# An attention and expert kernel on one core: block attention's q and k from the product of their weights, the layer norm's variance spread by the mean matmul, reciprocals and roots on ScalarE

## The chip, the cores and the metric

The kernel runs on one core of one Trainium2 chip. The metric is the device time of one execution in microseconds (us). A core has five engines with a queue of instructions each: TensorE (PE; its weight loads are PEld in the profile), VectorE (DVE), ScalarE (ACT), GpSimd (POOL) and SyncE (SP, which here only issues transfers). Each works through its queue in order, and an instruction waits for semaphores that other engines raise.

## What is computed

The input is 8 images of 256 channels and 32x32 positions (1024 tokens). Layer 0 is a group norm, full attention with 8 heads of 32 channels, a diffusion of the values over the grid and a projection. Layer 1 follows, on tokens:

```python
t = _to_tokens(x)
t = t + _L1_attn_ref(_ln_t(t), Wq, bq, Wk, bk, Wv, bv)
t = t + _L1_ffn_ref(_ln_t(t), ...)
```

`_ln_t` is a layer norm over the 256 channels, `(v - m) / sqrt(s + eps)`. `_L1_attn_ref` is attention in which a token sees itself and 3 neighbours on each side:

```python
Q = x @ Wq.T + bq
K = x @ Wk.T + bk
V = x @ Wv.T + bv
scores = jnp.einsum('bnd,bnwd->bnw', Q, Kw) / scale      # Kw: the 7 keys around a token
scores = jnp.where(valid[None], scores, -inf)
probs = jax.nn.softmax(scores, axis=-1)
return jnp.einsum('bnw,bnwd->bnd', probs, Vw)
```

`_L1_ffn_ref` runs all 8 experts (three 256x256 matmuls each) on every token and mixes them by a gate.

## The kernel before

Channels lie on partitions, in two tiles of 128 (`CT`), and tokens in the free dimension, in two halves of 512. Matmuls of layer 0 and of the experts split their operands into a high and a low float32r part; those of the block attention and the layer norm are plain float32, which the profile shows as two records for each matmul.

**The loop over images.** `attention_phase` treats an image b in 64 units (4 pairs of heads, 16 units each). In a unit, PE computes scores of one tile of keys for two heads (`scores`, L888), ACT their `exps` (L1130) and, two units at a time, PE sums values and denominators (`attend`, L867). Between these, PE computes scores by rows for the next heads (`row_scores`, L837), whose maxima DVE takes (`row_max`, L1311) before those heads start; a table says how many row tiles stand in each unit, 0 to 2. The same units of image b also carry the projections of image b + 1 and, as `post`, layer 1's attention of image b - 1. So image 7's `post` runs after the loop, alone on the engines; there ACT and POOL also split the experts' weights (`weights_hi`, `expert_w_lo`). Then the gate is computed (L1050) and `expert_phase` follows, which the change does not touch.

**The order of `post`** is written out in two tables. `post_stages` gives each stage's unit in the loop on each engine, `last_post_stages` its step for image 7. A layer norm is: `mean` (PE multiplies by a matrix of 1/256, so every partition gets the mean), `deviation` (DVE), `square` (ACT), then `sum_squares` (POOL adds the two channel tiles), `variance` (PE: eight one-column matmuls, one for each 128 tokens; DVE adds eps), `layer_norm_power` (POOL: power of -0.5, then a diagonal matrix from it), `spread` (PE: a matrix of ones times the diagonals, so that each partition gets each token's factor) and `normed` (DVE multiplies). There are two norms (`ln` 0 and 1) for each image.

**A block.** The window attention runs in 9 blocks of 114 tokens (112 in the last), with 120 keys. On PE: `window_project_k` and `window_project_q` (L981, four matmuls each), `window_project_v` (L1002), `window_scores` (L1010), `window_turn` (a transpose, L1018), `window_values` (L1026). ACT adds the biases to k and q (four activations, L1185), copies v, does the softmax's exp and normalizes, and copies the transpose (L1212). DVE adds the mask, takes the maximum and the reciprocal, and adds the result to `x2`. All these use two PSUM banks (6 and 7, `Q`), in the order that the tables give.

**The heads' denominators.** `drain_attended` (ACT, L1117 and L1118) copies denominators and values out of PSUM, `invert_sums` (DVE, L1333) takes the reciprocal of 128 partitions by 512 in four pieces in four consecutive units, and `mix_on` (POOL, for an image's last half DVE) multiplies. This happens four times for an image: three times within the loop's units, and once at its end, after the last `attend`.

**The front.** A first block loads and splits the weights; the next block begins for every engine when all engines have ended it. In the front, PE computes one bias (L419), DVE splits weights, POOL makes constants, ACT has nothing.

## Time and the profile before

| | us |
|---|---|
| median of 3 runs (3144.93 to 3153.43) | 3148.15 |
| the profiled execution | 3153.49 |
| its span, from the first instruction to the last | 3151.9 |

| engine | busy us | share of the span |
|---|---|---|
| PE | 2940.3 | 93% |
| DVE | 1838.8 | 58% |
| ACT | 1581.6 | 50% |
| POOL | 476.4 | 15% |

The mean granted clock of TensorE is 0.969. A share is a mean over the front, the loop over images, the last image's `post` and the experts, which have different limits. Matmuls are pipelined and their ends are modelled: groups of them overlap, and a busy PE can contain short waits.

### The profile page before, as it was taken

The page shows a single profiled execution, that of the slowest core. Times are in us where ns is not written, and L with a number is a line of the kernel's source. Part 1 is how long each engine was busy: PE and PEld are TensorE (multiplying, and loading weights), DVE is VectorE, ACT ScalarE, POOL GpSimd, SP SyncE. Part 2 cuts the span into 40 slices and gives each one's busy share as a digit, 9 for nine tenths or more (in the row PEclk, how much of TensorE's full clock was granted, in tenths as well). Part 3 has the DMA queues.
Part 4 walks back from the last instruction along what each step waited for, and adds up shares of the span by engine and source line. Part 5 has one row for each costly group of instructions (what it writes and reads, how often), then busy time and mean ns, then how long its engine had stood idle before and what let it go on. Part 6 is the DMA issues. An engine that isn't in the chain of part 4 may idle for free. (4 is left out here: it accounts for less than half of the span.)

```text
span 3151.9 us, 43262 instructions
## 1 busy us (share of the span) xinstructions
PE 2940.3 (93%) x15220; PEld 1949.0 (62%) x15220; DVE 1838.8 (58%) x3276; ACT 1581.6 (50%) x2876; POOL 476.4 (15%) x334
## 2 busy tenths in 40 slices
PE   4899999999999999999999997789999999999998
PEld 3434555555555555455455554568888888888887
DVE  3564565565565565565565553246666666666666
ACT  1444554554554554554554453335555555555554
POOL 3121222222222222222222102400000000000000
PEclk9998999999999999999999998869999999999999
DMA  3112114114114114113113113110000000000000
GB/s 104 34 21 68 21 21 108 21 21 108 21 21 108 21 21 108 21 25 105 21 25 91 21 21 94 67 42 21 34 7 33 13 33 33 7 33 18 28 20 13
DMA packets 40202, 130.63 MB, mean 41 GB/s; under 512 B 6728, under 2 KB 16080, under 8 KB 34768
## 3 DMA queue, kind: packets, MB, share of 16 engines
q1 hardware_dynamic: 35808, 112.59, 13.2%
q0 software_dynamic: 4208, 15.73, 1.9%
q8 instruction: 96, 1.57, 0.2%
q14 instruction: 90, 0.74, 0.1%
HBM read 43.89 MB, written 33.55 MB: 25 GB/s over the span
## 5 line engine op out<-in xcount | busy, mean ns | idle before, releaser
L1311 DVE TENSOR_REDUCE row_max<-bank 128x1 f32<-128x512 f32 x1024 | 658.3, 685 | 493.5 <-PE bank L837 492.3
L1130 ACT ACTIVATE prob<-bank 128x512 f32<-128x512 f32 x1024 | 557.2, 597 | 436.3 <-PE bank L888 433.4
L867 PE MATMUL bank<-prob,v 128*32 128x512 f32 x2048 | 512.9, 623 | 0.0
L867 PE MATMUL bank<-prob,ones 128*32 128x512 f32 x2048 | 512.2, 623 | 0.0
L837 PE MATMUL bank<-stack 96*128 96x512 f32 x1024 | 418.4, 462 | 73.7 <-DVE row_max L1311 29.7
L888 PE MATMUL bank<-stack 98*128 98x512 f32 x1024 | 398.5, 460 | 16.6 <-ACT prob L1130 11.5
L837 PEld LDWEIGHTS bank<-stack 96*128 96x128 f32 x1024 | 177.0, 191 | 352.4 <-DVE row_max L1311 167.1
L1770 ACT ACTIVATE z<-z,norm_shift,norm_scale 128x512 f32<-128x512 f32 x256 | 199.2, 778 | 259.1 <-DVE h_lo L1814 259.1
L1759 ACT ACTIVATE z<-z,norm_shift,norm_scale 128x512 f32<-128x512 f32 x256 | 198.9, 777 | 224.7 <-DVE h_lo L1801 166.0
L1801 DVE TENSOR_TENSOR h_lo<-z,h_hi 128x512 fp32r<-128x512 f32 x256 | 176.7, 690 | 225.6 <-ACT h_hi L1761 225.5
L888 PEld LDWEIGHTS bank<-stack 98*128 98x128 f32 x1024 | 186.6, 193 | 114.2 <-ACT prob L1130 54.4
L867 PEld LDWEIGHTS bank<-prob,v 128*32 128x32 f32 x2048 | 99.6, 112 | 236.9 <-issue 209.9
L1810 DVE TENSOR_TENSOR z<-z,gate 128x512 f32<-128x512 f32 x256 | 177.4, 693 | 117.0 <-ACT z L1770 117.0
L1691 PE MATMUL z<-x_hi,expert_w_hi 128*128 128x512 f32 x512 | 200.4, 391 | 3.4 <-DVE x_lo L1796 3.3
L1691 PE MATMUL sum<-h_hi,expert_w_hi 128*128 128x512 f32 x512 | 199.4, 389 | 2.7 <-DVE h_lo L1814 2.6
L1691 PE MATMUL z<-x_hi,expert_w_lo 128*128 128x512 f32 x512 | 200.1, 391 | 0.0
L1691 PE MATMUL z<-x_lo,expert_w_hi 128*128 128x512 f32 x512 | 200.0, 391 | 0.0
L1691 PE MATMUL sum<-h_lo,expert_w_hi 128*128 128x512 f32 x512 | 199.2, 389 | 0.0
L1691 PE MATMUL sum<-h_hi,expert_w_lo 128*128 128x512 f32 x512 | 199.2, 389 | 0.0
L1691 PE MATMUL z<-h_lo,expert_w_hi 128*128 128x512 f32 x512 | 199.2, 389 | 0.0
L1691 PE MATMUL z<-h_hi,expert_w_hi 128*128 128x512 f32 x512 | 199.2, 389 | 0.0
L1691 PE MATMUL z<-h_hi,expert_w_lo 128*128 128x512 f32 x512 | 199.2, 389 | 0.0
(198 smaller groups left out, 4871.1 us busy)
## 6 DMA issues: line engine op xcount, KB each, us to landing
stack<-qk_parts SPq DMA_DIRECT2D x192, 256.0 KB, 4.9
xin<-x SPq DMA_DIRECT2D x8, 1024.0 KB, 5.7
x<-x SPq DMA_DIRECT2D x8, 1024.0 KB, 4.9
tokens_after_attention<-x SPq DMA_DIRECT2D x8, 1024.0 KB, 3.9
tokens_normed<-xn_padded SPq DMA_DIRECT2D x8, 1024.0 KB, 8.1
x_normed<-tokens_normed SPq DMA_DIRECT2D x8, 1024.0 KB, 4.8
tokens<-tokens_after_attention SPq DMA_DIRECT2D x8, 1024.0 KB, 4.8
out<-tokens POOLq DMA_DIRECT2D x16, 512.0 KB, 3.2
```

The lines of the kernel that those rows point to most:

```text
L837: pe.matmul(M[half].tile[:, :], stack[s][0:SHIFT, 0, t * P:(t + 1) * P], stack[s][0:SHIFT, 1, half * HALF:(half + 1) * HALF], start=True, ...
L867: last = pe.matmul(O[half][col:col + HD, :], ones[:, 0:HD] if i else v[:, t, h * HD:(h + 1) * HD], prob[:, u % 4, ab, :], start=t == 0, st ...
L888: pe.matmul(T[ab].tile[:, :], stack[s][0:STACK, 1, t * P:(t + 1) * P], stack[s][0:STACK, 0, half * HALF:(half + 1) * HALF], start=True, st ...
L1130: act.activation(prob[:, u % 4, ab, :], T[ab].tile[:, :], ACT.Exp, scale=HEAD_SCALE)\
L1311: dve.tensor_reduce(mx[:, h % 2, t, half:half + 1], M[half].tile[:, :], AXX, ALU.max)\
L1691: last = pe.matmul(tile[:, :], w[:, e, which, k, o], r[:, k], start=start and k == 0 and j == 0, stop=stop and k == CT - 1 and j == 2)
L1759: act.activation(z1[:, :], Z1[m][:, :], ACT.Relu, scale=scale[:, 0, e, m:m + 1], bias=shift[:, 0, e, m:m + 1]).then_inc(z1_made, 1)
L1770: act.activation(z2[:, :], Z2[m][:, :], ACT.Relu, scale=scale[:, 1, e, m:m + 1], bias=shift[:, 1, e, m:m + 1]).then_inc(z2_made, 1)
L1801: dve.tensor_tensor(h1l[:, step % 2, m], z1[:, :], h1h[:, step % 2, m].bitcast(F32), ALU.subtract)\
L1810: dve.tensor_tensor(z2[:, :], z2[:, :], gate[:, e, tokens_of(half)], ALU.mult).then_inc(h2_gated, 1)
```

## The change

Scores need only q·k. With qᵀk = xᵀ(Wqᵀ Wk)x + terms of the biases, one projection by the product of the weights takes the place of two: `wqk` is made in the front, one activation of each channel tile adds its bias (`yb`), and the other terms of the biases go into an extra column of the v projection (`C + 1` columns), which the mask instruction adds, and into the mask itself. All 120 tokens of a block with its margin get scores, so the mask is centred and tiles have 120 rows where they had 114. The layer norm's variance is the mean matmul over the squares of both channel tiles, so every partition has it; ACT forms its power of -0.5 as exp(-0.5 ln(v + eps)), and DVE multiplies. The denominators' reciprocal is exp(-ln d): ACT's copy out of PSUM becomes Ln, and an Exp of 128 partitions follows for each quad's half. POOL's part of the norm and DVE's reciprocals of 128x128 go. In the loop, stages of `post` keep their distances; the projection has one unit where it had two, and the norm's units move by one.

```diff
-LAST_NORM_AT = 7 + 5 * NBLK + 3
+FIRST_BLOCK_AT = 8
+BLOCK_STEP = 5
+LAST_NORM_AT = FIRST_BLOCK_AT + BLOCK_STEP * (NBLK - 1) + 6
...
-RECIP_AT = {UNITS + 10: (0, 0), 2 * UNITS + 2: (0, 1), 3 * UNITS + 10: (1, 0)}
-RECIPS = 4
-MIX_AT = {n + RECIPS: half for n, half in RECIP_AT.items()}
+MIX_AT = {UNITS + 11: (0, 0), 2 * UNITS + 3: (0, 1), 3 * UNITS + 11: (1, 0)}
...
@@ post_stages @@
-            put("pe", n + half + 6, "spread", (ln, half))
+            put("pe", n + half + 5, "variance", (ln, half))
+            put("act_early", n + half + 6, "rstd", (ln, half))
             put("dve_early", n + half + 7, "normed", (ln, half))
-        put("pe", n + 4, "variance", (ln, 0))
-        put("dve_early", n + 5, "variance", (ln, 0))
...
-        put("pe", n, "project_k", (j,))
-        put("pe", n + 1, "project_q", (j,))
-        put("act_early", n + 2, "project", (j,))
-        put("pe", n + 2, "project_v", (j,))
+        put("pe", n, "project", (j,))
+        put("act_early", n + 1, "project", (j,))
+        put("pe", n + 1, "project_v", (j,))
...
@@ front: PE, then ACT @@
+                for c in range(CT):
+                    for k in range(CT):
+                        pe.matmul(bank[1 + c][:, 0:C + 1], raw[:, 0, k, c * P:(c + 1) * P], raw[:, 1, k, :],
+                                  start=k == 0, stop=k == CT - 1)
+                for m in range(CT):
+                    for k in range(CT):
+                        pe.matmul(bank[3][:, m:m + 1], raw[:, 1, k, m * P:(m + 1) * P], wb[:, 0, k:k + 1],
+                                  start=k == 0, stop=k == CT - 1)
+                for k in range(CT):
+                    last = pe.matmul(bank[3][:, CT:CT + 1], ones[:, :], bqk[:, k:k + 1], start=k == 0, stop=k == CT - 1)
...
+                act.activation(yb[:, :], bank[3][:, 0:CT + 1], ACT.Copy).then_inc(qk_copied, 1)
+                for c in range(CT):
+                    act.activation(wqk[:, c, :], bank[1 + c][:, 0:C], ACT.Copy)
+                    act.activation(wv[:, c, C:C + 1], bank[1 + c][:, C:C + 1], ACT.Copy)
...
+                act.activation(win_mask[:, :, :], win_mask[:, :, :], ACT.Identity, bias=yb[:, CT:CT + 1])
...
@@ loop: PE @@
+            def variance(b, ln, half):
+                n = slice(half * HALF, (half + 1) * HALF)
+                pe.wait_ge(sq_made, b * 4 + ln * 2 + half + 1)
+                Q[half].wait_free(pe, b, ("variance", ln))
+                for c in range(CT):
+                    last = pe.matmul(Q[half].tile[:, :], mean_c[:, :], squares[:, c, n], start=c == 0, stop=c == CT - 1)
...
-                if n == LAST_POST_NORM_AT + 4:
+                if n == LAST_POST_NORM_AT + 2:
                     pe.wait_ge(feat_in, 2 * 16)
                     logits_of(0, feat)
...
@@ loop: ACT @@
+            act.preload_act_table_set("natural_log_exp_and_others")
...
-                act.activation(den[here, n], O[half][other, :], ACT.Copy).then_inc(attended_out, 1)
+                act.activation(den[here, n], O[half][other, :], ACT.Ln).then_inc(attended_out, 1)
                 act.activation(att[here, n], O[half][here, :], ACT.Copy, scale=al[here, 0:1]).then_inc(attended_out, 1)
+                if pair % 2:
+                    act.wait_ge(attended_out, FREE + 2 * (b * HALVES + k + 1))
+                    act.activation(den[:, n], den[:, n], ACT.Exp, scale=-1.0).then_inc(inverted, 1)
...
+            def rstd(b, ln, half):
+                to = squares[:, 0, half * HALF:(half + 1) * HALF]
+                Q[half].wait_ready(act, b, ("variance", ln))
+                act.activation(to, Q[half].tile[:, :], ACT.Ln, bias=eps[:, :]).then_inc(Q[half].free, 1)
+                Q[half].wait_drained(act, b, ("variance", ln))
+                act.activation(to, to, ACT.Exp, scale=-0.5).then_inc(rstd_made, 1)
...
-                for col, which, to, n in ((0, 1, kb, mm), (2 * P, 0, qb, nn)):
-                    for m in range(CT):
-                        last = act.activation(to[:, m, 0:n], Q[j % 2].tile[:, col + m * P:col + m * P + n], ACT.Identity,
-                                              bias=wb[:, which, m:m + 1])
+                for m in range(CT):
+                    last = act.activation(qb[:, m, 0:mm], Q[j % 2].tile[:, m * P:m * P + mm], ACT.Identity, bias=yb[:, m:m + 1])
...
@@ loop: DVE @@
-                dve.reciprocal(den[:, n], den[:, n]).then_inc(inverted, 1)
...
-                dve.tensor_tensor(sm[0:nn, 0:mm], Q[j % 2].tile[0:nn, 0:mm], win_mask[0:nn, kind, 0:mm], ALU.add).then_inc(Q[j % 2].free, 1)
+                dve.scalar_tensor_tensor(sm[0:mm, 0:mm], Q[j % 2].tile[0:mm, 0:mm], vb[0:mm, C:C + 1], win_mask[0:mm, kind, 0:mm],
+                                         ALU.add, ALU.add).then_inc(Q[j % 2].free, 1)
```

How the order of instructions moves shows at three places. The first is PE's queue in units 7 and 8 of an image in the loop, where the first norm ends and the first block begins (bank 6 and 7 are `Q`; L888 are scores, L837 row scores). Before:

```order
L981 MATMUL bank6<-xn_padded,window_w 128x120 x4
L975 MATMUL bank7<-squares_or_block,ones 128x512
L888 MATMUL bank2<-stack0_57 128x512
L888 MATMUL bank3<-stack1_58 128x512
L837 MATMUL bank0<-stack3_60 128x512
L837 MATMUL bank1<-stack3_60 128x512
L981 MATMUL bank6<-xn_padded,window_w 128x114 x4
L888 MATMUL bank2<-stack0_57 128x512
```

And after:

```order
L890 MATMUL bank2<-stack0_57 128x512
L890 MATMUL bank3<-stack1_58 128x512
L839 MATMUL bank0<-stack3_60 128x512
L839 MATMUL bank1<-stack3_60 128x512
L979 MATMUL bank6<-xn_padded,window_qk_w 128x120 x4
L890 MATMUL bank2<-stack0_57 128x512
```

One group of four projection matmuls and the spreading matmul are gone, and the remaining group stands where the q projection stood.

The second place is ACT's queue in units 6 and 7 (prob are the exps). Before:

```order
L1130 ACTIVATE prob_63<-bank2 128x512
L1130 ACTIVATE prob_63<-bank3 128x512
L1127 REGISTER_ALU
L199 REGISTER_ALU
L1130 ACTIVATE prob_63<-bank2 128x512
```

And after:

```order
L1174 ACTIVATE squares_or_block<-bank6,eps 128x512
L197 REGISTER_ALU
L1176 ACTIVATE squares_or_block<-squares_or_block 128x512
L1119 REGISTER_ALU
L193 REGISTER_ALU
L1122 ACTIVATE prob_63<-bank2 128x512
L1122 ACTIVATE prob_63<-bank3 128x512
L1174 ACTIVATE squares_or_block<-bank7,eps 128x512
```

The Ln and Exp of each half's variance stand ahead of the unit's two exps. ACT's queue holds two loads of function tables after the change, one in the front and one at the start of the next block, where it held one at the start of that block; none is inside the loop.

The third place is PE's queue in image 7's `post`, from the first norm's means on. Before:

```order
L958 MATMUL bank6<-x2,mean_c 128x512 x2
L958 MATMUL bank7<-x2,mean_c 128x512 x2
L966 MATMUL bank6<-mean_c,squares_or_block 128x1 x8
L975 MATMUL bank6<-squares_or_block,ones 128x512
L975 MATMUL bank7<-squares_or_block,ones 128x512
L981 MATMUL bank6<-xn_padded,window_w 128x120 x4
L981 MATMUL bank6<-xn_padded,window_w 128x114 x4
L1002 MATMUL bank7<-window_w,xn_padded 120x256 x2
```

And after:

```order
L960 MATMUL bank6<-x2,mean_c 128x512 x2
L960 MATMUL bank7<-x2,mean_c 128x512 x2
L968 MATMUL bank6<-squares_or_block,mean_c 128x512 x2
L968 MATMUL bank7<-squares_or_block,mean_c 128x512 x2
L979 MATMUL bank6<-xn_padded,window_qk_w 128x120 x4
L991 MATMUL bank7<-window_v_w,xn_padded 120x257 x2
```

Each half's variance is now two matmuls of 512 columns, with nothing of POOL's between them and the projection.

## Rows read from the trace of the kernel before

**Rows 1.** The chain of waits, its first long piece (start us, us, what).
```profile
2092.51 5.35 PE z L1691 x12
```

**Rows 2.** Windows: length, busy us (x) of PE, PEld, DVE, ACT, POOL, PEclk, DMA share, GB/s.
```profile
640.00:880.00 240.00, 228.01 (x1340) 130.51 (x1340) 144.31 (x277) 127.07 (x266) 53.34 (x36) 0.99 0.20 50
2000.00:2080.00 80.00, 56.49 (x224) 40.95 (x223) 20.33 (x51) 18.06 (x44) 22.35 (x11) 0.67 0.11 41
```

**Rows 3.** Waits, 640 to 880 us (who waited for whom: total us, times, longest).
```profile
PEld bank L837 <- DVE row_max L1311: 20.4, 40, 1.6
PE bank L837 <- DVE row_max L1311: 3.2, 5, 0.9
```

**Rows 4.** Groups of instructions by form on PE, 640 to 880 us.
```profile
L981 PE MATMUL bank<-xn_padded,window_w 128*128 128x114 f32 x64 | 8.4, 275 | 0.0
L958 PE MATMUL bank<-x,mean_c 128*128 128x512 f32 x16 | 7.5, 592 | 0.0
L966 PE MATMUL bank<-mean_c,squares_or_block 128*128 128x1 f32 x32 | 3.7, 245 | 0.0
L975 PE MATMUL bank<-squares_or_block,ones 128*128 128x512 f32 x8 | 4.1, 593 | 0.0
```

**Rows 5.** Timeline of PE in the loop, a group of the q projection and what follows.
```profile
1054.63 1.04 PE L981 MATMUL bank<-xn_padded,window_w 128*128 128x114 f32 x8
1055.44 0.71 PE L888 MATMUL bank<-stack 98*128 98x512 f32 x2
```

**Rows 6.** Groups by form on DVE and ACT, whole span.
```profile
L1333 DVE RECIPROCAL denominators<-denominators 128x128 f32<-128x128 f32 x128 | 117.5, 935 | 26.5 <-ACT attended L1118 24.9 <-DVE shift_parts L1325 1.4
L1130 ACT ACTIVATE prob<-bank 128x512 f32<-128x512 f32 x1024 | 557.2, 597 | 436.3 <-PE bank L888 433.4
L1185 ACT ACTIVATE squares_or_block<-bank,window_bias 128x114 f32<-128x114 f32 x128 | 38.5, 360 | 0.0
```

**Rows 7.** Timeline of the front: DVE, ACT, PE.
```profile
17.68 2.50 DVE L411 CAST stack<-minus_one 32x1024 fp32r<-32x1024 f32 x4
20.46 1.28 ACT L1081 ACT_TABLE_LOAD   x1 [20.46 <-PEq L339]
15.58 1.87 PE L419 MATMUL bank<-v_bias_scaled,v_diffused 128*128 128x1 f32 x8 [15.58 <-DVE v_bias_scaled L405]
34.43 0.79 PE L784 MATMUL bank<-xn_hi,qkv_w_hi 128*128 128x512 f32 x1 [9.93 <-POOL xn_lo L654]
```

**Rows 8.** Timeline of the last image's first norm: DVE, ACT, PE.
```profile
1930.72 3.39 DVE L1333 RECIPROCAL denominators<-denominators 128x128 f32<-128x128 f32 x4 [3.48 <-ACT attended L1118]
1947.54 1.22 DVE L1405 TENSOR_TENSOR xn_padded<-x,bank 128x1024 f32<-128x1024 f32 x1 [0.50 <-PE bank L958]
1948.79 1.06 ACT L1176 ACTIVATE squares_or_block<-xn_padded 128x1024 f32<-128x1024 f32 x1 [0.66 <-DVE xn_padded L1405]
1936.31 0.79 PE L784 MATMUL bank<-mix_parts,proj_w_hi 128*128 128x512 f32 x1 [6.99 <-DVE mix_parts L560]
1943.90 3.59 PE L958 MATMUL bank<-x,mean_c 128*128 128x512 f32 x8
1962.35 2.94 PE L981 MATMUL bank<-xn_padded,window_w 128*128 128x120 f32 x16
```

**Rows 9.** Timeline of one of the last image's blocks.
```profile
1989.78 1.08 ACT L1185 ACTIVATE squares_or_block<-bank,window_bias 128x120 f32<-128x120 f32 x4
1989.93 0.31 PE L1018 MATMUL bank<-ident,squares_or_block 114*120 114x114 f32 x1 [0.33 <-ACT squares_or_block L1206]
1991.16 0.67 PE L1026 MATMUL bank<-squares_or_block 120*128 120x114 f32 x4 [0.92 <-ACT squares_or_block L1212]
```

**Rows 10.** Timeline of PE in the last image's second norm.
```profile
2026.02 5.29 PE L958 MATMUL bank<-x,mean_c 128*128 128x512 f32 x8 [0.76 <-DVE x L1439]
2037.55 6.97 PE L1050 MATMUL bank<-gate_w,v_diffused 128*128 128x8 f32 x32
2049.54 6.97 PE L1050 MATMUL bank<-gate_w,xn_padded 128*128 128x8 f32 x32 [1.41 <-DVE xn_padded L1415]
```

More of the change, by code:

```diff
@@ L132, in last_post_stages @@
             put("act", n + half, "square", ln, half)
[L133 to L137 removed]
+            put("pe", n + half + 2, "variance", ln, half)
+            put("act", n + half + 2, "rstd", ln, half)
+            put("dve", n + half + 2, "normed", ln, half)
     for j in range(NBLK):
         n = 9 + 3 * j
[L140 to L141 removed]
+        put("pe", n - 1, "project", j)
         put("act", n, "project", j)
@@ L351, in _ @@
                 sp.dma_start(al[:, 0:1], alpha.partition_broadcast(P)).then_inc(s_in["b"], 16)
+                for which in range(2):
+                    sp.dma_start(raw[:, which, :, 0:C], window_w[which].rearrange("(c p) o -> p c o", p=P)).then_inc(s_in["q"], 16)
+                sp.dma_start(wv[:, :, 0:C], window_w[2].rearrange("(c p) o -> p c o", p=P)).then_inc(s_in["q"], 16)
                 sp.wait_ge(s_zero, 1)
@@ L957, in mean @@
                 for c in range(CT):
-                    last = pe.matmul(Q[half].tile[:, :], mean_c[:, :], x2[:, c, half * HALF:(half + 1) * HALF],
-                                     start=c == 0, stop=c == CT - 1)
+                    last = pe.matmul(Q[half].tile[:, :], mean_c[:, :], x2[:, c, n], start=c == 0, stop=c == CT - 1)
                 last.then_inc(Q[half].ready, 1)
-            def variance(b, ln, _):
-                pe.wait_ge(sq_summed, b * 4 + ln * 2 + 2)
-                Q[0].wait_free(pe, b, ("var", ln))
-                for t in range(NT):
-                    last = pe.matmul(Q[0].tile[:, t:t + 1], squares[:, 0, t * P:(t + 1) * P], mean_c[:, 0:1],
-                                     start=True, stop=True)
-                last.then_inc(Q[0].ready, 1)
@@ L970, in spread @@
-            def spread(b, ln, half):
-                if half == 0:
-                    pe.wait_ge(diag_made, b * 2 + ln + 1)
-                Q[half].wait_free(pe, b, ("spread", ln))
-                pe.matmul(Q[half].tile[:, :], ones[:, :], sq[:, half * HALF:(half + 1) * HALF], start=True, stop=True)\
-                    .then_inc(Q[half].ready, 1)
-            def window_project(b, j, col, which, start, n):
+            def variance(b, ln, half):
+                n = slice(half * HALF, (half + 1) * HALF)
+                pe.wait_ge(sq_made, b * 4 + ln * 2 + half + 1)
+                Q[half].wait_free(pe, b, ("variance", ln))
+                for c in range(CT):
+                    last = pe.matmul(Q[half].tile[:, :], mean_c[:, :], squares[:, c, n], start=c == 0, stop=c == CT - 1)
+                last.then_inc(Q[half].ready, 1)
@@ L979, in window_project @@
+            def window_project(b, j):
+                mm = block_size(j) + 2 * WIN
+                k0 = first_key(j)
+                if j == 0:
+                    pe.wait_ge(normed_made, b * 4 + 1)
+                Q[j % 2].wait_free(pe, b, ("wy", j))
                 for m in range(CT):
                     for k in range(CT):
-                        last = pe.matmul(Q[j % 2].tile[:, col + m * P:col + m * P + n], w1[:, which, k, m * P:(m + 1) * P],
-                                         xw[:, k, start:start + n], start=k == 0, stop=k == CT - 1)
@@ L994, in window_project_v @@
+                last.then_inc(Q[j % 2].ready, 1)
             def window_project_v(b, j):
@@ L1059, in _ @@
                 post(B - 1, n, LAST_POST["pe"])
-            for half in range(2):
-                Q[half].wait_drained(pe, B - 1, ("spread", 1))
+            pe.wait_ge(normed_made, B * 4)
             last = logits_of(1, xw[:, :, 4:4 + N])
@@ L1211, in window_turn @@
                 Q[j % 2].wait_ready(act, b, ("wt", j))
-                act.activation(pt[0:mm, 0:nn], Q[j % 2].tile[0:mm, 0:nn], ACT.Copy).then_inc(Q[j % 2].free, 1)
+                act.activation(pt[0:mm, 0:nn], Q[j % 2].tile[0:mm, WIN:WIN + nn], ACT.Copy).then_inc(Q[j % 2].free, 1)
             def weights_hi(e):
@@ L1352, in turn_of_loop @@
                 if with_post:
-                    for piece in range(RECIPS):
-                        invert_sums(b - 1, 1, 1, piece)
                     mix_on(dve, b - 1, 1, 1)
@@ L1462, in _ @@
             turn_of_loop(B - 1, True, False)
-            for piece in range(RECIPS):
-                invert_sums(B - 1, 1, 1, piece)
             mix_on(dve, B - 1, 1, 1)
```

209 lines of the change are left out of this document (86 added, 123 removed).

## The prediction

> **What bounds the kernel now.** The first view to read is the chain of waits. Followed back from the last instruction it stays on TensorE (PE) in the expert phase, and its first long piece begins at 2092.51 us [rows 1]. The change does not touch anything behind that point, so some 1059 of the 3151.9 us stay. What is ahead of it moves that start.
>
> The windows come next. In 640 to 880 us, about one image of the pipelined loop, PE is busy for 228.0 of 240 us at a granted clock of 0.99, against 144.3 for VectorE (DVE), 127.1 for ScalarE (ACT) and 53.3 for POOL [rows 2]. The loop is therefore bound by PE's queue. In 2000 to 2080 us, in the part of the last image that stands alone, PE is busy for 56.5 of 80 us at 0.67, and the others are nearly empty [rows 2]: there a chain from engine to engine sets the time.
>
> The waits say how clean the first reading is. PE itself waits 3.2 us for DVE's row maxima in that loop window, and its weight loads wait another 20.4 us in 40 places for the same instruction [rows 3]. Matmul ends are modelled and hide such waits, so PE is less than 95% full: where an image's row tiles come two to a unit, DVE paces PE.
>
> **The change part by part.** The sum is made against the profiled execution, 3153.5 us with a span of 3151.9; it lies 5.3 us above the median of 3148.15.
>
> *The q projection goes.* Of a block's two groups of four fp32 matmuls on PE one is left. The 114-column groups are busy for 8.4 us in the window [rows 4]; their 64 records are eight blocks of an image's nine, so an image has 9.5 us. But modelled ends overlap. From the start of such a group (1054.63) to the next instruction (1055.44) it holds the queue for 0.81 us [rows 5], so 9 blocks cost 7.3 us. Images 0 to 6 do this inside the loop: 51 us at 7.3, 66 at 9.5. The order shows the removed group a unit ahead of the v projection, amid row and score matmuls with no wait of its own. Where DVE paces PE, part of the freed time becomes waiting. I take 6.9 an image, 48 us in all, and keep 26 (half of it refilled) and 66 as ends. A v projection one column wider and scores six columns wider are nothing next to 256 and 120.
>
> *The layer norm's variance.* Per image, the window has 7.5 us of mean matmuls (8 of them), 3.7 us of one-column variance matmuls and 4.1 us of spreading matmuls [rows 4]. The change drops the last two, 7.8 us, and adds 8 matmuls of the mean's form, 7.5 us. On PE it is a draw: 0. POOL loses work that nothing in the loop waits for in rows 3.
>
> *Reciprocals leave DVE.* Each takes 935 ns [rows 6]. In the loop three groups of four are placed in consecutive units, 11.2 us an image; each piece stands between row maxima that PE waits for. What PE can gain is bounded by what it shows as waits: 0 below, 3.2 us an image [rows 3] in 8 images, 25 us, above (the loads' waits mostly lie under running matmuls). I take 1.5 an image: 12 us.
>
> *ACT gets them.* Ln takes the place of a Copy of equal shape. Added are four 128x512 Exp an image, and four Ln with four Exp for the norms; at 597 ns each [rows 6] that is 7.2 us. Two of a block's four bias copies at 360 ns [rows 6] go: 18 × 0.36 = 6.5 us. The total stays, the places don't: the norm's Ln waits for the variance matmul at the head of ACT's queue, and the unit's two exps, on which PE's scores and attends depend, are queued behind it. By the order, PE has row scores, scores and the other half's variance to do meanwhile. Lower bound 0; upper bound all 7.2 us less nothing, in 7 images 50 us. I take 1 an image, 7 us, because ACT is 53% busy [rows 2].
>
> *The front.* The first block ends for all engines together: DVE's copies end at 20.18 (17.68 + 2.50), ACT's table load starts at 20.46 behind that barrier, and nothing needs it before PE's first projection at 34.43 [rows 7]. The change puts a chain in this block: behind PE's bias matmuls (15.58 + 1.87 [rows 7]) and two small DVE copies of, say, 0.5 us together, four fp32 matmuls of 257 columns, six of one column, then ACT's six instructions. At the full clock a 257-column matmul is 0.81 / 4 × 257 / 114 = 0.46 us, at the lower level 0.92; PE idled before [rows 7], so I take 0.92: 3.7 us. One-column ones cost 1.87 / 4 = 0.47: 2.8 us. ACT: 2 us for two copies of half an exp's size, a mask of 3/4 of one, and three short ones. The block then ends at 17.95 + 3.7 + 2.8 + 2.0 = 26.5, 6.3 later. Ends: 3.8 and 9.
>
> *The tail of the last image, outside the loop.* First, DVE's four reciprocals, 3.39 us at 1930.72, sit between the last attend and PE's next matmul at 1936.31, which waits 6.99 us [rows 8]; an Exp of 0.6 with a hop replaces them: −2.7. Second, the first norm: mean at 1943.90, block projection at 1962.35 [rows 8]. Now the second square ends at 1948.79 + 1.06 = 1949.85 [rows 8]; the first ended a DVE step earlier, about 1948.1. The first half's variance takes half of 3.59 [rows 8], 1.8 us, to 1949.9, Ln and Exp 1.2 to 1951.1, DVE's product, of the subtraction's shape at 1.22 [rows 8], to 1952.3. The projection starts 10 us earlier: −10. Third, the nine blocks: PE's transpose is done at 1989.93 + 0.31 = 1990.24, but ACT copies it only after the four bias copies (1989.78 + 1.08 = 1990.86), and PE's next matmul stands until 1991.16 [rows 9]. With two copies (0.54) ACT is free at 1990.32: 0.5 us a block at most, 0.44 taken: −4. The projection itself is hidden there: the transpose waited for ACT already [rows 9], so its removal gives nothing. Fourth, the second norm: from 2026.02 to the gate matmuls at 2049.54, 23.5 us [rows 10]. The other gate matmuls (6.97 us) now stand ahead of the variance: 5.3 of means, 7.0, 5.3 of variances at the means' rate, 1.2 of Ln and Exp, 1.2 of product make 20.0: −3.5. Together −20; ends −8 (only the second) and −28.
>
> Sum: 6.3 − 48 + 0 − 12 + 7 − 20 = −67 us. 3153.5 − 67 = 3086.5; less 5.3, against the median: **3081 us**. All best ends: 3.8 − 66 − 25 − 28 = −115, 3033; all worst: 9 − 26 + 50 − 8 = +25, 3173.
>
> **The clock in the tail.** With less to do, PE idles more per block there, and the granted clock is 0.67 already [rows 2], a mean of the two levels 1.2 and 2.4 GHz. The Trainium skill, TensorE: Matmul & The Clock Gate, section What's actually happening, says that the throttled level is the default and activity releases it. By that rule the change would slow the tail's own matmuls; the 0.67 in a stretch with 56.5 of 80 us busy agrees. The sum with it is rival 3's 3102, without it 3081.
>
> **Rivals.**
> 1. *DVE paces the loop.* Half of the 51 us returns as waits for row maxima, relief 0, ACT 2 an image: 6.3 − 26 + 14 − 20 = −26, 3122. For it: the 20.4 us of waiting loads [rows 3]. Against it: DVE is 60% busy [rows 2] and loses the reciprocals.
> 2. *The waits go too.* 66 off PE, relief 25, front 3.8, ACT 0, tail −20: −107, 3041. For it: the same 20.4 us, if reciprocals cause them; against it: the 0.81 us.
> 3. *The tail at the lower clock.* In each of nine blocks PE's chained matmuls double: transpose 0.31 and values 0.67 [rows 9], two v matmuls at 0.46 and two score matmuls at 0.2, 2.3 us: +21, 3102. For it: 0.67 where PE is 71% busy [rows 2]. Against it: part of these runs at the lower level already, and a slower PE is a busier one.
> 4. *Slower: ACT's queue.* At the four norm halves of an image the Ln holds ACT for a variance of 1.8 us and 1.2 of its own, and PE stands for all of it, plus three Exps of 0.6: 13.8 us an image, 97 in 7; −67 − 7 + 97 = +23, 3171. It decides from 74 / 28 = 2.6 us of PE standing at each half. Against it: the row and score matmuls that the order has in between. A load of function tables for each change between Ln and Exp (1.28 us, as the one in rows 7) would do the same, but the order has only two loads, both ahead of the loop.
>
> **Chances.** The forecast 0.60 (its own range 3062 to 3100), rival 1 0.16, rival 2 0.13, rival 3 0.06, rival 4 0.03, no net change 0.02. The range 3044 to 3118 leaves out the fourth, no change and about half each of rivals 1 and 2. About 0.3%, 9 us, is what a measurement of this kernel tells from no change: faster by more 0.95, within 0.02, slower 0.03.
>
> **What the changed profile would show.** Images in the loop come about 8 us closer to each other, with PE's busy share unchanged; no reciprocal of 128x128 on DVE; PE's waits for row maxima not above today's; waits of score matmuls for exps under 2 us an image, else rival 4 stirs. The first projection at about 40.7 us instead of 34.43. From the last attends to the first expert matmul some 20 us less, with a wait of PE for ACT in place of those for POOL. If an image gains under 4 us, the step with PE's 6.9 us is wrong; if it gains over 11, the waits were worth more than I took.

## The result and the profile after

The changed kernel takes 3113.4 us (median of 4 runs, 3100.6 to 3116.9) against 3147.75 us in the same runs: ratio 0.9881, 95% interval 0.9849 to 0.9913. The profiled execution took 3116.89 us, span 3115.3. Forecast were 3081 us and a range of 3044 to 3118.

The chain of waits of the changed kernel, at the start of the experts (start us, us, what):

```profile
2054.45 1.24 DVE x_lo L1775
2055.72 5.50 PE z L1670 x12
```

The first long piece begins at 2055.72 instead of 2092.51 [rows 1], 36.8 us earlier: the whole difference of the spans (36.6). To cut this up, an image is counted from one start of DVE's residual (`x<-bank,proj_bias,x`) to the next. Two such starts of the changed kernel, in DVE's timeline (start us, us, engine line op out<-in xcount [idle before <-releaser]):

```profile
1016.38 0.75 DVE L1330 SCALAR_TENSOR_TENSOR x<-bank,proj_bias,x 128x512 f32<-128x512 f32 x1 [0.17 <-PE bank L786]
...
1248.61 0.75 DVE L1330 SCALAR_TENSOR_TENSOR x<-bank,proj_bias,x 128x512 f32<-128x512 f32 x1 [0.17 <-PE bank L786]
```

| stretch, us | before | after | difference | forecast |
|---|---|---|---|---|
| to the first residual | 304.52 | 309.59 | +5.1 | +6.3 |
| six images in the loop | 1417.4 | 1407.0 | -10.4 | -53 in all seven |
| the last pass of the loop | 217.35 | 206.89 | -10.5 | (-2.7 besides) |
| last residual to the experts | 153.23 | 132.23 | -21.0 | -17.3 |

So the sums of front and tail came about as forecast, and the loop gave 20.9 us where 56 were expected. The stretches are those of the two profiled executions. An image of the kernel before, as a window (columns as in [rows 2]):

```profile
304.52:540.83 236.31, 224.82 (x1313) 128.90 (x1312) 140.22 (x266) 124.71 (x259) 53.46 (x36) 0.99 0.20 48
```

Windows of the changed kernel, for the stretch that [rows 2] shows, one image, 8 us of that image, the first mean to the second in the tail, and the whole tail:

```profile
640.00:880.00 240.00, 224.88 (x1235) 122.59 (x1237) 128.50 (x250) 130.10 (x259) 41.30 (x28) 0.96 0.20 49
1016.38:1248.61 232.23, 217.71 (x1217) 120.13 (x1216) 127.12 (x249) 127.50 (x253) 41.28 (x28) 0.99 0.21 51
1088.00:1096.00 8.00, 7.06 (x30) 4.41 (x33) 3.38 (x7) 5.17 (x10) 4.71 (x2) 0.57 0.13 28
1928.36:1999.88 71.52, 50.18 (x207) 36.78 (x205) 19.30 (x59) 32.94 (x77) 27.73 (x8) 0.79 0.26 83
1923.49:2055.72 132.23, 95.99 (x355) 66.17 (x354) 40.57 (x97) 44.97 (x95) 33.75 (x12) 0.72 0.25 82
```

In 640 to 880 us DVE lost 16 us and POOL 12; PE still looks busy for 94% of an image. The work on PE changed as costed (groups by form, 640 to 880 us): the second group of projections is gone, and the variance (L968) costs 7.5 us, where the one-column matmuls and the spreading cost 7.8 [rows 4].

```profile
L979 PE MATMUL bank<-xn_padded,window_qk_w 128*128 128x120 f32 x64 | 9.3, 294 | 0.0
L968 PE MATMUL bank<-squares_or_block,mean_c 128*128 128x512 f32 x16 | 7.5, 591 | 0.0
L960 PE MATMUL bank<-x,mean_c 128*128 128x512 f32 x16 | 7.5, 592 | 0.0
```

What PE waits for, in the same stretch (who waited for whom: total us, times, longest):

```profile
PE bank L839 <- DVE row_max L1305: 3.7, 6, 1.1
PE bank L839 <- DVE shift_parts L1319: 1.9, 3, 0.8
PE bank L890 <- ACT prob L1122: 1.7, 3, 1.1
PE bank L839 <- DMA stack<-qk_parts: 1.7, 2, 0.9
PE bank L847 <- DVE row_max_whole L1310: 1.5, 2, 1.0
...
PEld bank L839 <- DVE row_max L1305: 19.7, 39, 2.0
```

The row maxima's two rows are nearly what they were (20.4 and 3.2 us [rows 3], now 19.7 and 3.7), though DVE has no reciprocals of 128x128 left. The tail, in PE's timeline:

```profile
1928.36 3.59 PE L960 MATMUL bank<-x,mean_c 128*128 128x512 f32 x8
1932.63 3.70 PE L968 MATMUL bank<-squares_or_block,mean_c 128*128 128x512 f32 x8 [0.69 <-ACT squares_or_block L1168]
1937.32 1.15 PE L979 MATMUL bank<-xn_padded,window_qk_w 128*128 128x120 f32 x8 [0.98 <-DVE xn_padded L1395]
...
1999.88 5.60 PE L960 MATMUL bank<-x,mean_c 128*128 128x512 f32 x8 [0.76 <-DVE x L1420]
2005.31 3.63 PE L1039 MATMUL bank<-gate_w,v_diffused 128*128 128x8 f32 x32
2008.80 3.68 PE L968 MATMUL bank<-squares_or_block,mean_c 128*128 128x512 f32 x8
2015.18 4.98 PE L1039 MATMUL bank<-gate_w,xn_padded 128*128 128x8 f32 x32 [2.70 <-DVE xn_padded L1395]
```

First mean to first projection takes 9.0 us instead of 18.5 [rows 8], the nine blocks to the second mean 62.6 instead of 63.7, from there to the last gate matmuls 15.3 instead of 23.5 [rows 10], and these 5.0 instead of 7.0.

The front, PE, then ACT:

```profile
17.94 3.77 PE L432 MATMUL bank<-window_qk_w_raw 128*128 128x257 f32 x8 [0.43 <-issue]
21.50 1.71 PE L436 MATMUL bank<-window_bias,window_qk_w_raw 128*128 128x1 f32 x8
23.07 0.99 PE L439 MATMUL bank<-window_bias_product,ones 128*128 128x1 f32 x4
39.66 0.80 PE L786 MATMUL bank<-xn_hi,qkv_w_hi 128*128 128x512 f32 x1 [9.92 <-POOL xn_lo L679]
```
```profile
24.09 0.17 ACT L445 ACTIVATE window_qk_bias<-bank 128x3 f32<-128x3 f32 x1 [21.88 <-PE bank L439]
...
24.79 0.65 ACT L451 ACTIVATE win_mask<-win_mask,window_qk_bias 128x384 f32<-128x384 f32 x1
```

The first projection starts at 39.66 instead of 34.43 [rows 7].

### The profile page after: what moved, and what is told of

Its sections match the earlier page's. It is cut to its first block and busy times, and to the rows that moved or that the text cites. A ratio compares the mean times of both kernels' runs of the same rounds, so it can differ in the third digit from the quotient of the medians.

```text
span 3115.3 us, 41523 instructions
## 1 busy us (share of the span) xinstructions
PE 2897.2 (93%) x14472; PEld 1879.6 (60%) x14472; DVE 1734.1 (56%) x3134; ACT 1608.9 (52%) x2835; POOL 380.2 (12%) x271
## 5 line engine op out<-in xcount | busy, mean ns | idle before, releaser
L839 PE MATMUL bank<-stack 96*128 96x512 f32 x1024 | 429.4, 471 | 82.6 <-DVE row_max L1305 32.1
L890 PE MATMUL bank<-stack 98*128 98x512 f32 x1024 | 394.7, 456 | 26.3 <-ACT prob L1122 17.3
```

Of the source, the lines that this page charges most:

```text
L839: pe.matmul(M[half].tile[:, :], stack[s][0:SHIFT, 0, t * P:(t + 1) * P], stack[s][0:SHIFT, 1, half * HALF:(half + 1) * HALF], start=True, ...
L890: pe.matmul(T[ab].tile[:, :], stack[s][0:STACK, 1, t * P:(t + 1) * P], stack[s][0:STACK, 0, half * HALF:(half + 1) * HALF], start=True, st ...
```

## The experiments

All ratios are to the kernel before on the same chip. The first theory, T: in the loop the freed time comes back as waits for the next late thing and as a lower granted clock; the gain is in the tail. Rival A: ACT's additions cost in the loop what the projection gained. Rival B: DVE's reciprocals were what PE waited for.

**1. The denominators alone** (the kernel before, with Ln and Exp on ACT in place of DVE's reciprocals).

```diff
-                act.activation(den[here, n], O[half][other, :], ACT.Copy).then_inc(attended_out, 1)
+                act.activation(den[here, n], O[half][other, :], ACT.Ln).then_inc(attended_out, 1)
...
+                    act.activation(den[:, n], den[:, n], ACT.Exp, scale=-1.0).then_inc(inverted, 1)
...
```

> The kernel before with one part of the change alone: the heads' denominators inverted by Ln and Exp on ACT, no reciprocals on DVE. Theory T (in the loop freed time returns as waits and as a lower granted clock; the gain is in the tail): 2.7 us in the tail and 0 to 5 in the loop, 3140 to 3145. Rival A (ACT's additions cost in the loop what the projection gained): three Exps an image hold up the exps, 1 to 2 us an image, so 3150 to 3160. Rival B (DVE's reciprocals were what PE waited for): 12 to 25 us less, 3120 to 3133.

Measured 3156.1 us, ratio 1.0004 (0.9985 to 1.0023): no difference. T had 3140 to 3145, so it missed. The last pass of the profiled execution is 2.8 us shorter than before, the tail 2.0. Its six images add up to 14 us more, but five of them stand at a granted clock of 0.97, and there they take 238.8 to 239.3 us, as the one image of the kernel before at that clock does (239.0). So A is not shown by them, and DVE's 11 us of reciprocals an image gave PE nothing in the loop: B falls.

**2. The norm alone** (the kernel before, with the mean matmul over the squares, Ln and Exp; projections and denominators as before).

```diff
+            put("pe", n + half + 4, "variance", (ln, half))
+            put("act_early", n + half + 5, "rstd", (ln, half))
...
```

> The kernel before with one part alone: the variance by the mean matmul over both channel tiles, the root by Ln and Exp on ACT, nothing of the norm on POOL. T: 13 us less in the tail (10 in its first norm, 3 in its second), 0 in the loop: 3135. Rival A: the four Ln and Exp at the head of ACT's queue cost 2 us an image in the loop, 14 in all, so 3149. Rival B does not speak of it: 3135.

Measured 3122.3 us, ratio 0.9900 (0.9875 to 0.9925): 29 us against this chip's 3151.6, more than twice the 13 that T had. Images take 235.0 to 236.8 us at a clock of 0.99, the tail 133.1 us. The norm brings nearly the whole tail (20 us), and its part of ACT's additions costs nothing in the loop: A does not hold for it. The stretch to the first residual, in which the norm does not run, is 7.6 us shorter in this profile, at a clock of 0.94 from the first projection on instead of 0.91: that much is not the edit's.

**3. The single projection alone** (the kernel before, with `wqk`).

```diff
-        put("pe", n, "project_k", (j,))
-        put("pe", n + 1, "project_q", (j,))
+        put("pe", n + 1, "project", (j,))
...
```

> The kernel before with one part alone: one projection by the product of the weights, with its products in the front. All: front 5 to 6 us more, tail 4 less. T: the last image's loop pass gains its 7, the six passes before it 1 to 2 each: 3130 to 3138. Rival A and B: every pass gains the 6.9 to 7.3 us of the prediction: 3148 + 5 - 4 - 50 = 3099.

Measured 3136.2 us, ratio 0.9936 (0.9912 to 0.9959). T's range has it, that of A and B does not. Images take 233.7 to 237.9 us at clocks of 0.96 to 0.98, where five of the six before stand at 0.99: four matmuls a block are gone from PE, and the loop's seven passes are 7 us shorter. Tail 152.5, as before.

**4. q's matmuls back, unread** (the changed kernel; their result is used by nothing).

```diff
+        put("pe", n - 1, "unread", (j,))
...
+                        pe.matmul(Q[j % 2].tile[:, 260 + m * 124:260 + m * 124 + nn], wqk[:, k, m * P:(m + 1) * P],
+                                  xw[:, k, k0:k0 + nn], start=k == 0, stop=k == CT - 1)
...
```

> The changed kernel with q's four matmuls put back into PE's queue in the loop, one unit ahead of the projection, where a group stood before; nothing reads them, the output is the same. T: the six steady passes get 0 to 2 us longer each, the last one 7: 3113 + 7 to 19, so 3120 to 3132, and the dip of the granted clock some 72 us into each image becomes rarer. Rival A: all seven passes get the 7.3 us back, 3113 + 51 = 3164.

Measured 3109.9 us, ratio 0.9859 (0.9832 to 0.9886), not slower than without them; the seven passes take 1616.4 us against 1613.9. Both ranges missed: four matmuls a block cost nothing in the total. But T's sign came true: the low clock some 72 us into each image is gone from all six images of the trace, and all executions show a higher clock than those of the changed kernel (0.971 to 0.977 against 0.966 to 0.969). Two images of this kernel:

```profile
294.59:529.96 235.37, 223.33 (x1289) 126.79 (x1288) 127.14 (x249) 127.86 (x253) 41.49 (x28) 0.99 0.20 48
1000.76:1232.88 232.12, 220.05 (x1289) 126.21 (x1288) 127.18 (x248) 127.81 (x253) 41.34 (x28) 1.00 0.21 51
```

At 0.99 an image takes 235.4 us, that of the changed kernel 232.2; at 1.00 it is as short as the changed kernel's at 0.99. So the matmuls are not free: at the same granted clock they cost some 3.4 us an image, and the higher clock gives that back.

**5. Row tiles later in the second pair** (the changed kernel).

```diff
-             (0, 1, 1, 2, 1, 1, 2, 1, 1, 1, 0, 2, 2, 1, 0, 0),
+             (0, 0, 2, 2, 1, 1, 2, 1, 1, 1, 0, 2, 2, 1, 0, 0),
```

> The changed kernel, but in the second pair's 16 units the row tiles begin 0, 0, 2, 2 instead of 0, 1, 1, 2; sum and work are the same. In the changed kernel PE's first row matmul of that pair (image + 70 us) waits 1.17 us for the DMA that fills its stack, and right behind it the granted clock falls to about 0.55 for 8 us. Theory (time freed on PE comes back as waits for the next late thing, and as a lower granted clock behind them): the wait goes and with it the fall, 1 to 4 us in each of seven images, 7 to 28 in all, ratio to the kernel before 0.979 to 0.986 instead of 0.988. Rival (the fall of the clock there has another cause than that wait, or DVE's row maxima pace the loop anyway): the wait goes to another place, the ratio stays within 0.987 to 0.990.

Measured 3101.9 us, ratio 0.9832 (0.9809 to 0.9854), inside the theory's range, but not by its way. The wait for the DMA does not go: it is 0.54 to 1.00 us in the six images, where it was 0.82 to 1.17, and the low clock is left in three of them, behind waits of 0.61, 0.98 and 1.00, and gone behind 0.54, 0.67 and 0.88. Run 4 has that wait too, in this image with 1.11 us:

```profile
1071.63 0.73 PE L842 MATMUL bank<-stack 96*128 96x512 f32 x2 [1.11 <-DMA stack<-qk_parts]
```

The clock behind it stays at 1.00. So that wait by itself does not bring the low clock. Six images add up to 1398 us, 9 less: a small gain, and their mean clock is 0.983 instead of 0.975.

**6. Half of each row maximum** (the changed kernel; DVE reads 256 of the 512 columns).

```diff
-                    dve.tensor_reduce(mx[:, h % 2, t, half:half + 1], M[half].tile[:, :], AXX, ALU.max)\
+                    dve.tensor_reduce(mx[:, h % 2, t, half:half + 1], M[half].tile[:, 0:HALF // 2], AXX, ALU.max)\
```

> The changed kernel, but a row maximum is taken over 256 of its 512 columns (that part of the computation is left out), so DVE's two maxima of a row tile cost about 0.4 us each instead of 0.685 and PE's row banks come free sooner; no matmul changes. It asks what the prediction's rival 1 asserts: that DVE paces PE in the loop. Theory: PE's row matmuls wait 3.7 us an image for row maxima; that much at most goes, 0 to 4 us an image, 0 to 28 in all, ratio 0.979 to 0.988. Rival 1: the weight loads' 19.7 us of waits for row maxima are PE's time too; 8 us an image or more goes, over 56 in all, ratio under 0.971.

Measured 2999.3 us, ratio 0.9528 (0.9501 to 0.9554): 114 us less, 14 an image. A maximum took 0.42 us instead of 0.685. The gain is four times the most that T allowed: DVE's maxima hold PE in the loop, as the prediction's rival 1 has it. A part of the 14 us goes with the clock, which stands at 0.99 to 1.00 in these images. Windows and load waits of this kernel for one image (496 to 717 us):

```profile
496.00:717.00 221.00, 210.75 (x1214) 118.54 (x1213) 92.83 (x248) 126.78 (x253) 41.32 (x28) 0.99 0.22 52
```
```profile
PEld bank L839 <- DVE row_max L1305: 6.7, 14, 1.7
```

No matmul was taken away, yet PE's busy time fell by 7 us and its load waits for maxima from 19.7 to 6.7. Where the time sits is seen in the timeline of all engines in the changed kernel, at two row tiles that stand close:

```profile
1102.21 0.73 PE L839 MATMUL bank<-stack 96*128 96x512 f32 x2
1102.75 1.29 DVE L1305 TENSOR_REDUCE row_max<-bank 128x1 f32<-128x512 f32 x2 [1.50 <-PE bank L839]
1103.49 0.19 PEld L839 LDWEIGHTS bank<-stack 96*128 96x128 f32 x1 [0.99 <-DVE row_max L1305]
1103.49 1.10 PE L839 MATMUL bank<-stack 96*128 96x512 f32 x2 [0.55 <-DVE row_max L1305]
...
1104.03 1.29 DVE L1305 TENSOR_REDUCE row_max<-bank 128x1 f32<-128x512 f32 x2
1104.09 0.19 PEld L839 LDWEIGHTS bank<-stack 96*128 96x128 f32 x1 [0.41 <-DVE row_max L1305]
...
1104.43 0.63 PE L890 MATMUL bank<-stack 98*128 98x512 f32 x2
```

The first tile's two matmuls start at 1102.21, the second tile's at 1103.49: PE's queue stands for 1.28 us at work of some 0.5, until DVE has read the bank. Of this 0.55 is shown as a wait, and the rest lies in records that look busy; the second tile's record of 1.10 holds another wait, that of its second load.

**7. The second norm a unit later** (the changed kernel).

```diff
-LAST_NORM_AT = FIRST_BLOCK_AT + BLOCK_STEP * (NBLK - 1) + 6
+LAST_NORM_AT = FIRST_BLOCK_AT + BLOCK_STEP * (NBLK - 1) + 7
```

> The changed kernel, but the second norm's stages stand one unit later, as they did in the kernel before, so DVE's product of that norm no longer stands ahead of the last row maximum of the image, for which PE's transpose now waits 0.95 us. Theory: up to 1 us in each of seven images goes, ratio 0.986 to 0.988 (a change that these rounds can hardly tell). Rival: the wait only moves to the next row tile or to the image's first scores; no change.

Measured 3105.5 us, ratio 0.9847 (0.9824 to 0.9869). The 0.95 us wait is gone, one for an exp grows from 1.07 to 1.35; the interval overlaps that of the changed kernel, so theory and rival can't be told apart.

**8. Reciprocals back on DVE** (the changed kernel).

```diff
-                act.activation(den[here, n], O[half][other, :], ACT.Ln).then_inc(attended_out, 1)
+                act.activation(den[here, n], O[half][other, :], ACT.Copy).then_inc(attended_out, 1)
...
+                dve.reciprocal(den[:, n], den[:, n]).then_inc(inverted, 1)
```

> The changed kernel with the denominators' reciprocal undone: ACT copies the denominators, DVE takes four reciprocals a quad's half. Layer norm and single projection stay. Done alone, ACT's Ln and Exp cost the kernel before 11 us in the loop and gave 2 at its end. Theory: that adds, so undoing it here gives 5 to 10 us, ratio 0.984 to 0.987. Rival B (DVE's reciprocals are what PE's waits for row maxima came from): undoing costs 12 us or more, ratio above 0.991.

Measured 3111.9 us, ratio 0.9859 (0.9832 to 0.9885). Six images 5 us less, last pass 3.9 more, the tail 6 more (it lies between 131 and 137 us, up to DVE's first `x_lo`, in all kernels with the new norm). The ratio is as T had it, but no difference from the changed kernel can be told. B's range is missed. Of the loop's missing 35 us A explains at most these 5, and as the mean clock of the six images is 0.981 here and 0.975 in the changed kernel, not even these are shown.

Theory D, formed after run 6: in the loop PE is held at row tiles by DVE's maxima, in records that look busy; PE work between two tiles lies under them. Rival C: it is TensorE's clock that takes back what is freed.

**9. Unread q matmuls and halved maxima** (runs 4 and 6 together).

> The changed kernel with row maxima over 256 of 512 columns (part of the computation left out, as in the run before) and with q's four matmuls a block put back into the loop, unread. With full maxima the same four matmuls cost nothing. Theory D (in the loop PE is held at row tiles by DVE's maxima, in matmul records that look busy; PE work between two row tiles lies under them, so removing it gives little): with maxima halved the cover is thinner, and the four matmuls cost 4 to 7 us in each of seven images, 28 to 50 in all; ratio to the kernel before 0.962 to 0.969, against 0.953 without them. Rival C (it is TensorE's clock that takes back what is freed: less work, lower granted clock): they cost nothing again; ratio 0.951 to 0.956.

Measured 3020.9 us, ratio 0.9587 (0.9561 to 0.9614): 22 us over run 6 (24 in the loop's passes), so the ratio lies between the two ranges. An image without the matmuls (run 6), then one with them:

```profile
717.38:936.32 218.94, 209.52 (x1217) 118.97 (x1216) 93.36 (x248) 126.61 (x253) 41.31 (x28) 1.00 0.22 55
724.11:947.24 223.13, 215.81 (x1289) 126.78 (x1288) 93.34 (x248) 127.22 (x253) 41.35 (x28) 1.00 0.22 54
```

At a clock of 1.00 the matmuls cost 4.2 us an image, on the mean of six images 3. In run 4 they cost nothing, yet at an equal clock some 3.4 there too. So most of the difference between the two runs is the clock, which the matmuls raised in run 4 and which was at 0.99 to 1.00 here with and without them. That is C's mechanism, though not its forecast for this run. D's cover of maxima is worth under 1 us an image.

**10. The kernel before with halved maxima.**

> The kernel before with row maxima over 256 of 512 columns, the same part of the computation left out. Its distance from the changed kernel with the same halving (ratio 0.953) is what the change is worth where DVE holds PE less. Theory D: the loop's gain comes out nearer to what its matmuls cost, 35 to 50 instead of 21 us, with the tail's 21 and the front's 5 a distance of 51 to 66 us; ratio 0.969 to 0.974. Rival C: the distance is that of the full kernels, 37 us; ratio 0.963 to 0.966.

Measured 3048.9 us, ratio 0.9680 (0.9654 to 0.9706). Against run 6 the change is worth 50 us instead of 34, and its loop 37 instead of 21 (1563.4 to 1526.0): as D had it for the loop, for the total just under the 51 expected. But the images of both halved kernels have the same mean clock (0.992), while with full maxima it falls from 0.986 to 0.975. At an equal clock an image gains 4 us by the change with full maxima and with halved ones (see the table below), so the number is D's and the cause is not.

**11. Another table of row tiles** (the changed kernel, nothing left out).

```diff
-ROW_TILES = ((2, 1, 0, 2, 1, 1, 2, 1, 1, 1, 0, 1, 1, 2, 0, 0),
-             (0, 1, 1, 2, 1, 1, 2, 1, 1, 1, 0, 2, 2, 1, 0, 0),
-             (0, 0, 2, 2, 1, 1, 1, 2, 1, 0, 0, 2, 2, 2, 0, 0),
-             (0, 0, 2, 2, 2, 2, 1, 2, 1, 0, 0, 2, 1, 1, 0, 0))
+ROW_TILES = ((1, 2, 0, 2, 1, 2, 1, 2, 0, 1, 0, 2, 0, 2, 0, 0),
+             (0, 0, 0, 2, 1, 2, 1, 2, 1, 1, 1, 2, 1, 2, 0, 0),
+             (0, 0, 1, 2, 1, 2, 1, 2, 1, 1, 0, 2, 1, 2, 0, 0),
+             (0, 0, 1, 2, 1, 2, 1, 2, 1, 1, 0, 2, 1, 2, 0, 0))
```

> The changed kernel with another table of row tiles: two tiles stand in odd units, where attends lie between them, and one or none in even units, where only scores do; the sum is the same, 16 for each pair of heads. Nothing is left out. Theory D: of an image's some 25 places where two tiles stand close and a tile's two matmuls hold PE for 0.8 to 1.3 us instead of 0.5, about half go, 2 to 5 us an image, 14 to 35 in all; ratio 0.977 to 0.984. Rival C: the work is the same and so is the time; ratio 0.986 to 0.990. If the tiles come too late for the heads that need them, it is slower than that.

Measured 3092.8 us (3089.1 to 3094.2), ratio 0.9810 (0.9785 to 0.9835), the lowest median of a version that leaves nothing out; its interval overlaps those of runs 5 and 12. Images in the loop take 229.5 us on the mean, 5.0 less. Its windows and some of PE's waits in one image, the longest first:

```profile
763.30:992.14 228.84, 213.99 (x1217) 120.51 (x1216) 126.95 (x249) 126.81 (x253) 41.31 (x28) 0.99 0.21 52
```
```profile
PE bank L839 <- DVE shift_parts L1319: 3.2, 4, 0.9
PE bank L1015 <- ACT squares_or_block L1206: 3.1, 1, 3.1
PE bank L847 <- DVE row_max_whole L1310: 1.5, 2, 1.0
PE bank L839 <- DVE row_max L1305: 1.5, 2, 0.9
```

From the start of a row tile's instruction to the next one on PE, row tiles with their waits take 47.5 us an image instead of 52.1: the same work in another order holds PE less there, as D has it. A new wait of 3.1 us stands where no row tile is left to do, the last pass is 6.3 us longer, and at an equal clock an image is only some 1.5 us shorter (229.6 and 231.2 us at 0.985, where the changed kernel has 232.2 and 231.7). Most of the 5.0 us goes with the clock, whose mean rises from 0.975 to 0.990.

**12. One tile into that wait, and run 7's edit.**

```diff
-             (0, 0, 0, 2, 1, 2, 1, 2, 1, 1, 1, 2, 1, 2, 0, 0),
+             (0, 0, 1, 2, 1, 1, 1, 2, 1, 1, 1, 2, 1, 2, 0, 0),
...
-LAST_NORM_AT = FIRST_BLOCK_AT + BLOCK_STEP * (NBLK - 1) + 6
+LAST_NORM_AT = FIRST_BLOCK_AT + BLOCK_STEP * (NBLK - 1) + 7
```

> The changed kernel with the table of row tiles of the run before, in which one tile of the second pair moves to unit 2, where PE now waits 3.1 us for ACT's copy of a block's transpose and has no row tile to do meanwhile, and with the second norm one unit later again. Nothing is left out. Theory D: of that wait 1 to 2 us an image go and of the wait for the last row maximum up to 1, 7 to 21 us in seven images under the table alone (ratio 0.981); ratio 0.974 to 0.979. Rival: these waits move on to the next unit, as others did; ratio 0.980 to 0.983.

Measured 3097.3 us, ratio 0.9837 (0.9815 to 0.9859): no gain on run 11, as the rival had it.

```profile
PE bank L1015 <- ACT squares_or_block L1206: 2.7, 1, 2.7
PE bank L890 <- ACT prob L1122: 2.0, 3, 1.4
```

The wait for the transpose keeps 2.7 of its 3.1 us, the one for exps grows from 0.6 to 2.0, and the granted clock of an image is 0.97 to 0.98 instead of 0.99.

## Why the prediction was right, and where it was wrong

The time lies inside the range, 4.6 us from its slow end, and faster was right. That the sum held is the width of the range more than its mechanism: the loop fell short by 35 us, and front and tail, 5 us better than forecast, made up a little of it. The parts:

*What bounds the kernel.* "The loop is therefore bound by PE's queue" is the step that failed. PE's 228 of 240 busy us [rows 2] contain waits: with halved maxima an image gets 14 us shorter without losing a matmul, 9 of them at an equal clock. The second thing that the sum lacks is the clock: it takes the loop's 0.99 [rows 2] as given and asks about the clock only in the tail. The prediction had the sign of it, the 20.4 us of load waits and the modelled ends [rows 3], and gave that rival 0.16 because DVE is 60% busy and loses its reciprocals. Both were bad reasons. A share says nothing of two tiles that stand 1.3 us apart with 1.29 us of maxima each, and the reciprocals gave nothing when taken away alone.

*The q projection, -48.* Mis-sized. An image gained 1.7 us on the mean of six, under the 4 that the prediction named as the sign that its 6.9 is wrong. The images of a kernel differ by the granted clock, so the table takes the six images of the one profile of each kernel and gives the mean of length times clock. That product is an estimate of what an image takes with the upper level throughout, made from the two columns before it; within a kernel of the table the six products lie within about 3 us of each other, the lengths up to 5 apart.

| kernel | an image, us | granted clock | length times clock, us |
|---|---|---|---|
| before | 236.2 | 0.986 | 232.8 |
| before, single projection (run 3) | 235.6 | 0.971 | 228.7 |
| changed | 234.5 | 0.975 | 228.5 |
| changed, unread matmuls (run 4) | 234.3 | 0.990 | 232.0 |
| changed, other table (run 11) | 229.5 | 0.990 | 227.3 |
| before, halved maxima (run 10) | 225.3 | 0.992 | 223.5 |
| changed, halved maxima (run 6) | 220.9 | 0.992 | 219.2 |
| changed, halved, unread matmuls (run 9) | 223.9 | 0.996 | 223.1 |

At an equal clock the change is worth 4.3 us an image with full maxima and 4.4 with halved ones, where the sum had 6.9 + 1.5 - 1 = 7.4. Images at the same clock say the same: three before at 0.986 take 236.3 to 236.4 us, two after at 0.985 take 231.7 and 232.2. So of the 45 us forecast for six images some 26 came at an equal clock, and some 16 of these went back as the mean clock fell from 0.986 to 0.975. The 3 us an image that an equal clock leaves out, waits take: by PE's queue, start to start, k's and q's projections fall from 15.0 to 8.2 us, but row tiles with their waits grow from 49.5 to 52.1 and the transposes of maxima from 1.75 to 2.75 (images at 0.986 and 0.985).

*Norm on PE, 0.* Right: 10.5 us an image start to start in both kernels. *Reciprocals off DVE, -12:* wrong, nothing (run 1). *ACT's additions, +7:* no cost is shown; at most 5 us (runs 2 and 8).

*Last pass.* It came out 10.5 us shorter where a seventh of the loop's sum and 2.7 were forecast, 10 together; 2.8 of it is the reciprocals (run 1). Some of it is luck: this pass stands at a granted clock of 0.99 where it stood at 0.97.

*The front, +6.3.* The first projection starts 5.2 us later. PE's 257-column matmuls took 3.77 us as forecast (3.7), ACT 1.35 instead of 2.0.

*The tail.* The sum is near, its terms are not all. First norm -9.5 (forecast -10). Blocks -1.1 (-4): ACT's two copies less shorten some of the distances between block projections from 6.5 to 6.1 us, but from the first mean to the second the granted clock is 0.79 where it was 0.85: rival 3's mechanism, and the 3 us missing to the forecast are about what it can have cost (not tested apart). Second norm -8.2 (-3.5): the gate matmuls take 3.63 us where the sum used 6.97, and the variance 3.68 instead of 5.3. These were prices at a lower clock. The windows of the first gate matmuls, before, then after:

```profile
2037.55:2044.52 6.97, 6.97 (x34) 6.97 (x35) 0.17 (x1) 0.00 (x0) 3.54 (x2) 0.50 0.00 0
2005.31:2008.94 3.63, 3.63 (x34) 3.63 (x33) 1.22 (x1) 1.73 (x2) 0.00 (x0) 1.00 0.00 0
```

The last gate matmuls, not in the sum, give 2.0. Over the whole tail the granted clock is 0.72 in both kernels.

*Rival 1* has the nearest account of the loop: DVE holds PE, and about half of what the projection freed returns at row tiles and transposes of maxima. Its sum lacked the clock, which took back some 16 us more, and its 2 us an image for ACT did not show. *Rival 4* did not show: the scores' waits for exps are 1.7 us in 240, under the 2 us an image that the prediction named as its bound.

What stays open is what brings the low clock within the loop. All six images of the changed kernel have 8 us at 0.57 some 72 us after their start, those before do not. With the unread matmuls back (run 4) the images stand at 0.98 to 1.00, without them at 0.96 to 0.99, and the projection alone (run 3) has 0.96 to 0.98, so there less work on PE and a lower clock go together. The Trainium skill, TensorE: Matmul & The Clock Gate, section What's actually happening, has activity as what releases the clock; these images agree. But the amount of work is not all: runs 6 and 11 do the matmuls of the changed kernel and stand at 0.985 to 1.00. And the wait for the DMA ahead of that place does not decide it (runs 4 and 5).

## What to carry to other kernels

An engine at 95% is not shown to be the bound while its records are modelled: take the start-to-start time of its instructions at the places where it needs another engine, and halve that engine's work once to see what it is worth. Work taken off an engine gains only where nothing else is late at that place, and for PE only if the granted clock holds; here over half of what four matmuls a block cost came off at an equal clock, and the falling clock took over half of that back. So compare lengths at the same clock before a run is read: the unread matmuls seemed free until this was done. Serial chains outside the loop are the safer gain: a norm with fewer hops between engines gave nearly all of the tail's 21 us in one image.

## What the runs showed of the hardware

- The same 32 gate matmuls of 8 columns took 6.97 us at a granted clock of 0.50 (before), 3.63 at 1.00 and 4.98 at 0.72 (after).
- With less work on PE the loop's granted clock fell from 0.99 to 0.96 or 0.97 in four of six images; these take 3.8 us more than the other two. The same matmuls put back unread brought it to 0.98 to 1.00, at no cost in the total.
- One kernel's time follows the clock: of 18 executions of the kernel before in runs 1 to 4 the shortest took 3143.2 us at a mean clock of 0.972, the longest 3165.5 at 0.963.
